# A graph kernel on one core: the quads of gathered rows are summed three at a time

### Which function is being tuned?

```python
h = relu(layernorm(x))                                   # x: (6250, 256)
summed = jax.ops.segment_sum(h[src], dst, num_segments=6250)
h_neigh = (summed / jnp.maximum(deg, 1.0)[:, None]) @ w_neigh.T
x = x + h @ w_self.T + b_self + h_neigh
```

### What was edited?

A second list, `sum_step`, gives each quad the step of the last quad of its group of three. `near_sums` is called by it, on TensorE alone. The fetches (`fetch_step`), the selectors (`quad_step` less two) and the ends of tiles (`finish`) stay where they were; nine quads are three groups, so the last quad of a tile keeps its step.

```diff
     PACE = 7, 5
     LANDED = 3
+    TOGETHER = 3
...
         finish.append((quad_step[-1] - 2) // ST + 1)
+    sum_step = [quad_step[n - n % TOGETHER + TOGETHER - 1] for n in range(GT * GC)]
...
-    assert finish[-1] < DT - 1 and len(order) == TN and DT + 2 * GB == T and GT <= 2 * GB and max(fetch_step) < STEPS - ST and T == TN + 1 and DB % KB == 0 and CB == U and BC * KEYS <= 512
+    assert finish[-1] < DT - 1 and len(order) == TN and DT + 2 * GB == T and GT <= 2 * GB and GC % TOGETHER == 0 and 2 * TOGETHER <= RING and max(fetch_step) < STEPS - ST and T == TN + 1 and DB % KB == 0 and CB == U and BC * KEYS <= 512
...
-                        for n, at in enumerate(quad_step):
+                        for n, at in enumerate(sum_step):
                             if at == t * ST + s:
                                 near_sums(n)
```

### What did one profiled run look like?

One profiled execution on the slowest core, in us unless ns is written; L12 is line 12 of the kernel. 1 busy time (PEld: TensorE's weight loads), 2 busy tenths in 40 slices (PEclk: granted clock), 3 DMA queues, 4 the chain that ended last, 5 costly groups with the idle time before them and its releaser, 6 DMA issues.

```text
span 1162.0 us, 29643 instructions
## 1 busy us (share of the span) xinstructions
PE 1093.1 (94%) x11380; PEld 792.0 (68%) x11380; DVE 788.8 (68%) x1849; ACT 491.8 (42%) x957; POOL 531.4 (46%) x502
## 2 busy tenths in 40 slices
PE   3789999999999997899989999999999999999998
PEld 2667777777777775566666666676666666666665
DVE  6777878887864768665656666666666666666662
ACT  5445636333114464444343444444444444444441
POOL 3010111110003662676566666766667666667620
PEclk9799999999999999899999999999999999999999
DMA  8766655555561220233223233333333333333310
GB/s 259 215 210 202 191 159 163 163 156 162 174 220 46 73 74 27 73 98 90 87 81 89 87 96 94 89 92 91 91 96 92 88 99 89 93 90 96 95 35 19
DMA packets 72618, 131.93 MB, mean 114 GB/s; under 512 B 12414, under 2 KB 32594, under 8 KB 72492
## 3 DMA queue, kind: packets, MB, share of 16 engines
q1 hardware_dynamic: 51820, 75.25, 20.9%
q0 software_dynamic: 20672, 55.00, 16.6%
HBM read 117.25 MB, written 12.95 MB: 112 GB/s over the span
## 4 chain that ended last, share of the span: by engine, by line
PE 85%; DVE 7%; issue 2%; DVEq 2%; ACT 2%; DMA 2%; another core or an unknown queue 1%; ACTq 0%; SPq 0%
PE bank L1214 33%; PE couples L1207 10%; PE couples L1037 9%; PE bank L1233 7%; PE bank L982 7%; PE bank L994 6%; PE bank L1245 3%; PE bank L976 2%; PE bank L1225 2%; PE couples L1042 2%; DVE oreg L1645 1%; PE couples L947 1%; DMA kreg<-in_edge_attr_dram 1%; PE couples L982 1%; DVE oreg L1394 1%
## 5 line engine op out<-in xcount | busy, mean ns | idle before, releaser
L1214 PE MATMUL bank<-hreg,areg 128*128 128x512 f16 x1862 | 458.8, 384 | 0.0
L627 POOL DMA_INDIRECT wide<-h_table,aggn x332 | 363.9, 1096 | 202.7 <-PE couples L1207 122.0
L845 ACT ACTIVATE areg<-couples 128x784 bf16<-128x784 f32 x304 | 249.3, 823 | 380.3 <-PE couples L1207 336.5
L1214 PEld LDWEIGHTS bank<-hreg,areg 128*128 128x128 bf16 x1862 | 240.4, 144 | 96.0 <-issue 2.6
L1645 DVE TENSOR_TENSOR hids<-iota,kreg 128x1024 bf16<-128x1024 f16 (+1 forms) x304 | 177.5, 625 | 134.2 <-PE couples L1207 123.3
L1645 DVE TENSOR_TENSOR oreg<-iota,kreg 128x1024 bf16<-128x1024 f16 (+1 forms) x304 | 177.4, 625 | 39.2 <-PE couples L1207 29.5
L1037 PEld LDWEIGHTS couples<-oreg,kreg 128*64 128x64 f32 x3232 | 119.0, 144 | 65.2 <-issue 64.1
L1037 PE MATMUL couples<-oreg,kreg 128*64 128x48 f32 x3232 | 140.4, 232 | 21.5 <-DVE oreg L1394 17.5
L595 POOL TENSOR_TENSOR xr<-xr,b2bc 128x512 f32 x25 | 33.6, 1342 | 223.4 <-ACT h0buf L717 223.4
L1394 DVE TENSOR_TENSOR oreg<-iota,wide 128x384 f32<-128x384 f32 x202 | 122.9, 609 | 4.4 <-issue 1.3
L994 PE MATMUL bank<-wide,hids 128*128 128x256 f32 x400 | 104.2, 398 | 0.0
(11 more groups left out here) (176 smaller groups left out, 1117.4 us busy)
## 6 DMA issues: line engine op xcount, KB each, us to landing
kreg<-in_edge_attr_dram SPq DMA_DIRECT2D x202, 256.0 KB, 2.8
h_table<-hreg SPq DMA_DIRECT2D x25, 256.0 KB
xr<-in_x_dram SPq DMA_DIRECT2D x6, 1024.0 KB, 6.9
wide<-h_table,aggn POOLq DMA_INDIRECT x332
out_dram<-hbuf SPq DMA_DIRECT2D x38, 128.0 KB
out_dram<-h0buf SPq DMA_DIRECT2D x10, 128.0 KB
wide<-in_L_gnn_W_dram SPq DMA_DIRECT2D x2, 512.0 KB, 8.9
hids<-h_table,aggn POOLq DMA_INDIRECT x64
```

The costliest lines, as they stand in the source:

```text
L627: pool.indirect_dma_start(near_rows(n % RING, w), None, table, bass.IndirectOffsetOnAxis(ap=nearsrc[:, k:k + 1], axis=0)).then_inc(s_rows[ ...
L845: act.activation(step.rearrange("p (a k) -> p a k", a=2), cpl[s % 2][:, :, 0:BC * KEYS], ACT.Copy).then_inc(s_adj, 1)
L1214: ins = pe.matmul(bank[4 + par], adj[:, par, :, h], htab[:, h, :], start=(h == 0), stop=(h == TN - 1))
```

### How fast was the old version?

| | |
|---|---|
| median of 3 runs (lowest, highest) | 1150.4 us (1147.02, 1151.46) |
| the profiled execution's span | 1162.0 us |
| granted TensorE clock, mean | 0.982 |
| TensorE (PE) busy | 1093.1 us, 94% |
| VectorE (DVE) busy | 788.8 us, 68% |
| ScalarE (ACT) busy | 491.8 us, 42% |
| GpSimd (POOL) busy | 531.4 us, 46% |
| TensorE in the chain that ended last | 85% |

### What did the forecast say?

TensorE was taken to bound the stage after about 480 us. Saving by 66 quads, between 7 and 14 us, was taken as 11 us, less about 1 us for moved waits: forecast 1140 us, range 1134 to 1149.

### Did it help?

New time over old: 0.9876, so faster.

| | before | after |
|---|---|---|
| median (lowest, highest) | 1150.93 us (1147.02, 1152.22), 4 runs | 1135.18 us (1133.65, 1136.65), 4 runs |
| ratio, 95% interval | | 0.9876 [0.9859, 0.9894] |
| the profiled execution's span | 1162.0 us | 1133.5 us |
| TensorE busy | 1093.1 us, 94% | 1072.6 us, 95% |
| VectorE / ScalarE / GpSimd busy | 788.8 / 491.8 / 531.4 us | 787.8 / 494.5 / 521.7 us |

The kernel is faster by 1.24%: 1150.93 x 0.0124 = 14.3 us, between 12.2 and 16.2 us by the interval. The two profiled executions differ by 28.5 us, about twice as much. That of before has a span 11 us above the median of its kernel; in it ScalarE, VectorE and GpSimd were at some places released by something that the trace doesn't know (two such waits of VectorE, 9.6 us together), which no later profile of this study shows.

The account below looks back on a forecast made before the run.

Parts of the forecast that it names:

- TensorE bounds the stage: Stage after about 480 us: TensorE is busy 586.7 of 600 us, so time taken off it should come off the end.
- a lone quad costs 0.43 us: TensorE, dense products to quad to couples: 1.41 us instead of 1.31 ahead, then 0.33 us; 42.6 us in all.
- a quad behind another costs 0.22 us: Second and third quads on TensorE: 0.22 us if loads run ahead, 0.33 us if not; 66 quads save 14 or 7 us.
- something between: Saving on TensorE by 66 quads, taken as 11 us, between 14 us (loads run ahead) and 7 us (they don't).
- 1 us for waits: Deduction of about 1 us from the 11 us saving, for a few waits moved.
- GpSimd, four times released some 4 us later, catches up: Ring of six: quads 15, 51, 60 and 96 have fetches started some 4 us late; GpSimd, idle a third, catches up.
- The slower case: GpSimd lands following triples' rows late; TensorE waits 3 to 4 us at four or five; 1160 us; slower 0.05.

### Why was the prediction right?

Forecast were 1140 us (1134 to 1149), measured 1135.18 us. The main cause: the sums of gathered rows are 128*32 matmuls, four side by side, between 128*128 matmuls, and TensorE pays for each passage from one shape to the other and back, about 0.21 us in and out together. At both borders the weight load doesn't run ahead of its matmul. That the cost and the missing run-ahead come and go together is shown; whether the late load is what costs, or both follow from something else in the change of shape, these runs can't tell. One by one there were 99 such passages, in threes there are 33. The trace shows 0.43 us for a lone quad and 0.215 us for one right behind another; 66 x 0.215 = 14.2 us, and measured are 14.3 us (ratio 0.9876 [0.9859, 0.9894]). The Trainium skill, TensorEngine Tiling (Array Packing), section Tiling Modes, Key Properties, says: "Mode switching requires drain: Changing tiling mode (not just tile) drains the TensorE". The traces agree as far as they go: across the change no load runs ahead and 0.21 us are lost for both directions together, while from one 128*32 matmul to the next none are. A drain itself no row shows.

Point by point:

- That TensorE bounds the stage, so that what is taken off it comes off the end: right. After the change it is busy 593.4 of 600 us, and the measured gain of 14.3 us equals the 14.2 us summed over TensorE's rows alone.
- That a lone quad costs 0.43 us, of which 0.10 us lie at the entry: right. With the quads at the later step but set apart by dense products, one cost 0.46 us and the kernel took 1152.64 us; with 128*128 matmuls in their place and the same waits (sums that are not the reference's, 1194.34 us), the dense products ahead of them took 1.32 us instead of 1.41, and the loads ran ahead.
- That a quad behind another costs 0.22 us if its loads run ahead, 0.33 us if not: the first holds, in groups of three (0.76 us for twelve matmuls, in 32 of 33) and in pairs (0.55 us for eight; that kernel took 1141.07 us).
- The sum was the only loose step: "something between" 14 and 7 us, 11 us, less 1 us for waits. That 11 was a middle of two cases and not worked out from a row. The mechanism was right and this term too small, 11 us for 14. The loads do run ahead within a group, so the full 14 us came; and the waits cost nothing that can be seen. 1150.4 - 14.2 would have been 1136.2 us, measured are 1135.18.
- That GpSimd, four times released some 4 us later, catches up: right. It waited 27.1 us for places of the ring instead of about 9, 18 us more and so near the 16 us of the prediction, with one wait of 7.7 us; but TensorE waited for rows 0.7 us in the whole run. The slower case, 3 to 4 us of waiting at four or five groups, didn't come.
- A rival that the prediction didn't name, a gain from the later step itself, was tested twice: with the three quads at that later step but apart, the gain was gone (ratio 1.0028 [1.0014, 1.0042]); with 128*128 matmuls threes and ones took the same (1193.40 and 1194.34 us, ratios 1.0381 [1.0364, 1.0399] and 1.0388 [1.0359, 1.0416]).

### What carries over to other kernels?

Where narrow matmuls stand singly among full ones, add up what one of them costs from the start of the last piece ahead to the start of the next piece behind, not from its own length, and compare that with the columns that it streams: the rest is passage, and it is paid once for each group, not for each matmul. If the engine is the bottleneck and buffers allow a wait of some steps, collect the narrow ones; here the others' longer waits for the later release cost nothing, since they had idle time (GpSimd a third of it). To see whether a gap is due to the shape or to a semaphore, keep the waits and change the shape alone: with 128*128 matmuls behind the same waits the loads started 0.22 us ahead, as they did ahead of couples, where semaphores are waited for too. A weight load that starts together with its matmul, where its neighbours' start ahead, is the sign to look for.

### What did the runs show of the hardware?

- A weight load starts right behind the start of the matmul ahead of it, and so runs ahead of its own by 0.21 to 0.22 us behind a 128*128 matmul of 512 columns and by 0.04 us within couples (98 columns). From quad to quad of 128*32 it runs 0.21 to 0.22 us ahead too. Across the change between the two it doesn't, in either direction (0.00 to 0.01 us).
- Four 128*32 matmuls of 512 columns into four column groups take together as long as one 128*128 matmul of 512 columns, 0.215 us, once they follow their like. Standing alone they take twice that. So the gain of packing was 0.86 / 0.43 = 2 for a lone quad and 4 for each further one (full-width quads one by one took 1194.34 us against 1150.3 us).
- The passage is dearer with dense products behind the quad than with couples: the first dense product behind it takes 0.27 us to the next instead of 0.22 us. The kernel with the quads set apart, where 66 of 99 had dense products behind them, was 0.28% slower than the one before (66 x 0.046 = 3.0 us of 3.2). What makes that product longer stays open.
